# Layernorm statistics of a graph-attention kernel: VectorE's statistics operations for all eight pairs

## The chip, the cores and the metric

The kernel runs on all 8 cores of one Trainium2 chip (two dies of four cores). Each core works on its own eighth of the batches and holds all weights; the cores exchange nothing. The time is that of the device in microseconds, on the slowest core; lower is better.

## The reference

For 128 graphs of 64 nodes with 512 features (x) and an adjacency matrix (adj) it computes one layer of masked attention with 16 heads of 32 features, and a layernorm without scale or shift over the sum with x:

```
q = heads(x @ Wq + bq); k = heads(x @ Wk + bk); v = heads(x @ Wv + bv)
scores = einsum('bhqd,bhkd->bhqk', q, k) / sqrt(32)
scores = where(adj[:, None] == 0, -inf, scores)
out = softmax(scores) @ v                       # per head, heads joined again
y = x + out @ Wo + bo
return (y - mean(y)) / sqrt(var(y) + 1e-5)      # over the 512 features of a node
```

## The kernel before, in words

**Tiling.** A core has 16 graphs, taken as 8 pairs of two graphs: a pair is 128 rows (2 times 64 nodes), one for each partition, by 512 columns. Two groups of four pairs share the projections to q and k. Every fp32 operand of a large matmul is split into a high and a low part, and three products (high by high, high by low, low by high) are summed in PSUM.

**Stages of a pair p.** TensorE projects q, k and v (`project_qk`, `project_v`, lines 790 to 811) and computes the scores (L823). VectorE adds the mask (L587) and finds each row's maximum (L593); GpSimd subtracts it (`shift`, L309); ScalarE takes the exponential (L437); VectorE sums the rows and takes the reciprocal (`sum_rows`, L597 and L599); GpSimd multiplies by it (`divide`, L316). VectorE transposes 32x32 blocks (`transpose_blocks`, L608), ScalarE copies the half of the blocks that stay in their partitions (`copy_diagonal`, L446), and SyncE moves the other half across partitions by four transfers of 64 KB (`transpose_across`, L242). TensorE multiplies these probabilities by the values (`attend`, L840). ScalarE copies the result out as the high part (`attention_hi`, L452), VectorE forms the low part (`attention_lo`, L614), and TensorE projects it to the output (`project_out`, L858, L859 and, for the low part, L862). VectorE adds the residual, to which GpSimd has added the bias long before (`add_residual`, L620).

**Layernorm of pairs 0 to 6, before.** The add of L620 also gives the sum of each row (an accumulator output). GpSimd makes minus the mean of it (`negate_mean`, L330), ScalarE squares the deviations with another accumulator (`sum_squares`, L458), GpSimd forms variance plus epsilon, raises it to the power -1/2 and multiplies the mean by it (`inverse_deviation`, L336 and L341; `scale_mean`, L346), ScalarE normalises (`normalise`, L464), and SyncE stores (`store`, L251).

**Layernorm of pair 7, before and after the same.** Its output projection comes in two halves of 256 columns. For each, VectorE adds the residual (L628) and runs the statistics operation (L631); then it aggregates (L635) and adds epsilon (L637), GpSimd takes the power (L341), VectorE normalises the two halves (L643), and each half has its store.

**What sets the order.** Each engine has its own list, written out by hand at the end of its block, and works through it in order; semaphores count finished steps, and a wait holds everything behind it on that engine. SyncE has one list as well, for all transfers named here. TensorE's list (lines 865 to 913) is unchanged: near the end it is `project_out(4)`, `attend(5)`, `project_v(6)`, `project_v(7)`, `attend(6)`, `project_out(5)`, `attend(7)`, `project_out(6)`, `project_out(7)`. `attend(p)` waits for the pair's four transfers and for its values. A job in one of four PSUM banks waits until the bank's last job has been read out (`bank_free`, lines 214 to 227), among others by `add_residual`. Two buffers serve the transposed probabilities, three the scores, four the values.

Of the kernel before, what the change touches and what calls it, by code (L numbers as in the profile page):

```python
# [5 lines left out]
def graph_attention_layernorm(nc, xT, adjP, bias_cols, x, Wq, Wk, Wv, Wo, bo, out):  # L6
# [35 lines left out]
    with ctx:  # L42
# [21 lines left out]
        resid = sb("resid", [P, PAIRS, D])  # L64
        bo_rows = sb("bo_rows", [P, D])
        bv_rows = sb("bv_rows", [P, D])
        deviations_sq = sb("deviations_sq", [P, D])
        biases = sb("biases", [P, 3, CH])
        bq_col, bk_col, bv_col = (biases[:, i, :] for i in range(3))
        no_edge = sb("no_edge", [P, PAIRS, NODES])  # L70
# [2 lines left out]
        row_inv = sb("row_inv", [P, SB, HEADS])  # L73
        stats = sb("stats", [P, 2, nc.vector.BN_STATS_DIM])
        mean_var = sb("mean_var", [P, 2])
        y_sum = sb("y_sum", [P, PAIRS])
        minus_mean = sb("minus_mean", [P, PAIRS])
        squares = sb("squares", [P, PAIRS])
        scaled_mean = sb("scaled_mean", [P, PAIRS])
        var_eps = sb("var_eps", [P, PAIRS])  # L80
        rstd = sb("rstd", [P, PAIRS])
# [68 lines left out]
        mean_var_ready = sem("mean_var_ready")  # L150
        var_eps_ready = sem("var_eps_ready")
        rstd_ready = sem("rstd_ready")
        minus_mean_ready = sem("minus_mean_ready")
        squares_ready = sem("squares_ready")
        scaled_mean_ready = sem("scaled_mean_ready")
        last_var_eps_ready = sem("last_var_eps_ready")
        last_normed = sem("last_normed")
# [71 lines left out]
        @block.sync  # L229
        def _(sp):  # L230
            def load_weight(n, W):
                for c in range(CH):
                    sp.dma_start(staged[n][:, c, :], W[c * P:(c + 1) * P, :]).then_inc(w_in[n][c], 16)

            def transpose_across(p):


                sp.wait_ge(diagonal_ready, p + 1)
                for b in range(2):
                    for qh, kh in ((0, 1), (1, 0)):  # L240
                        src, dst = b * NODES + qh * DH, b * NODES + kh * DH
                        sp.dma_start(probsT[p % 2][dst:dst + DH, qh], blocksT[p % 2][src:src + DH, kh]  # L242
                                     ).then_inc(probsT_in[p % 2], 16)

            def store(p):
                for i, cols in enumerate(out_parts(p)):
                    if p < LAST:
                        sp.wait_ge(normed, p + 1)
                    else:
                        sp.wait_ge(last_normed, i + 1)  # L250
                    sp.dma_start(out_v[p * P:(p + 1) * P, cols], resid[:, p, cols]).then_inc(stored, 16)  # L251

            for i, cols in enumerate(halves(GN)):
                sp.dma_start(x_raw[:, 0, 0, cols], xT[:, i, 0, :]
                             ).then_inc(x_second_half_in if i else x_first_in[0], 16)
            for c in range(1, CH):
                sp.dma_start(x_raw[:, 0, c, :].rearrange("p (g n) -> p g n", g=HG), xT[:, 0:HG, c, :]
                             ).then_inc(x_first_in[c], 16)
                sp.dma_start(staged["q"][:, c, :], Wq[c * P:(c + 1) * P, :]).then_inc(w_in["q"][c], 16)
            load_weight("k", Wk)  # L260
            for i in range(2):
                cs = slice(i * CH // 2, (i + 1) * CH // 2)
                for g in range(HG):
                    sp.dma_start(x_raw[:, 1, cs, g * HOST_GN:(g + 1) * HOST_GN], xT[:, HG + g, cs, :]
                                 ).then_inc(x_next_in[i], 16)
            sp.dma_start(adj_sb, adjP).then_inc(adj_in, 16)
            sp.wait_ge(w_lo_ready["q"], CH)
            load_weight("v", Wv)
            sp.wait_ge(x_lo_first, 2)
            sp.wait_ge(x_lo_ready, x_lo_count(0, CH - 1))  # L270
            load_weight("o", Wo)
            sp.dma_start(bo_rows[:], bo.partition_broadcast(P)).then_inc(bo_in, 16)
            for g in range(PAIRS // 2):
                sp.dma_start(resid[:, g * 2:(g + 1) * 2, :],
                             x_v[g * 2 * P:(g + 1) * 2 * P, :].rearrange("(t p) d -> p t d", p=P)
                             ).then_inc(resid_in[g], 16)
            for i in range(0, 4):
                transpose_across(i)
            store(0)
            transpose_across(4)  # L280
            transpose_across(5)
            store(1)
            transpose_across(6)
            store(2)
            transpose_across(7)
            for i in range(3, 8):
                store(i)
            sp.wait_ge(stored, 16 * (PAIRS + 1))

        @block.gpsimd  # L290
        def _(pool):
# [33 lines left out]
                nc.gpsimd.tensor_tensor(resid[:, p, :], resid[:, p, :], bo_rows[:],  # L325
                                        ALU.add).then_inc(resid_biased, 1)

            def negate_mean(p):
                pool.wait_ge(y_ready, p + 1)
                nc.gpsimd.tensor_scalar(minus_mean[:, p:p + 1], y_sum[:, p:p + 1], -1.0 / D, None,  # L330
                                        ALU.mult).then_inc(minus_mean_ready, 1)

            def inverse_deviation(p):
                if p < LAST:
                    pool.wait_ge(squares_ready, p + 1)
                    nc.gpsimd.tensor_scalar(var_eps[:, p:p + 1], squares[:, p:p + 1], 1.0 / D, EPS,  # L336
                                            ALU.mult, ALU.add).then_inc(var_eps_ready, 1)
                    pool.wait_ge(var_eps_ready, p + 1)
                else:
                    pool.wait_ge(last_var_eps_ready, 1)  # L340
                nc.gpsimd.tensor_tensor(rstd[:, p:p + 1], var_eps[:, p:p + 1], minus_half[:],  # L341
                                        ALU.pow).then_inc(rstd_ready, 1)

            def scale_mean(p):
                pool.wait_ge(rstd_ready, p + 1)
                nc.gpsimd.tensor_scalar(scaled_mean[:, p:p + 1], minus_mean[:, p:p + 1], rstd[:, p:p + 1], None,  # L346
                                        ALU.mult).then_inc(scaled_mean_ready, 1)

            nc.gpsimd.memset(minus_half[:], -0.5).then_inc(half_ready, 1)
            pool.wait_ge(half_ready, 1)  # L350
# [15 lines left out]
            shift(3)  # L366
            divide(3)
            shift(4)
            negate_mean(0)
            shift(5)  # L370
            divide(4)
            inverse_deviation(0)
            scale_mean(0)
            divide(5)
            shift(6)
            negate_mean(1)
            negate_mean(2)
            shift(7)
            inverse_deviation(1)
            scale_mean(1)  # L380
            divide(6)
            divide(7)
            inverse_deviation(2)
            scale_mean(2)
            negate_mean(3)
            negate_mean(4)
            inverse_deviation(3)
            scale_mean(3)
            inverse_deviation(4)
            scale_mean(4)  # L390
            negate_mean(5)
            inverse_deviation(5)
            scale_mean(5)
            negate_mean(6)
            inverse_deviation(6)
            scale_mean(6)
            inverse_deviation(7)
# [2 lines left out]
        def _(act):  # L400
# [50 lines left out]
                wait(act, projected, p - 1)  # L451
                nc.scalar.copy(oT_hi[:, p % 2], attention_psum(p)).then_inc(oT_hi_ready, 1)  # L452

            def sum_squares(p):

                act.wait_ge(minus_mean_ready, p + 1)
                wait(act, squares_ready, p)
                nc.scalar.activation(deviations_sq[:], resid[:, p, :], ACT.Square, bias=minus_mean[:, p:p + 1],  # L458
                                     accum_out=squares[:, p:p + 1]).then_inc(squares_ready, 1)

            def normalise(p):

                act.wait_ge(scaled_mean_ready, p + 1)
# [48 lines left out]
            attention_hi(1)  # L512
            copy_diagonal(3)
            exponential(4)
            sum_squares(0)
            attention_hi(2)
            exponential(5)
            normalise(0)
            copy_diagonal(4)
            attention_hi(3)  # L520
            copy_diagonal(5)
            exponential(6)
            attention_hi(4)
            sum_squares(1)
            sum_squares(2)
            exponential(7)
            normalise(1)
            copy_diagonal(6)
            attention_hi(5)
            normalise(2)  # L530
            copy_diagonal(7)
            sum_squares(3)
            sum_squares(4)
            normalise(3)
            attention_hi(6)
            normalise(4)
            attention_hi(7)
            sum_squares(5)
            normalise(5)
            sum_squares(6)  # L540
            normalise(6)

        @block.vector
        def _(dve):
# [72 lines left out]
            def add_residual(p):  # L617
                dve.wait_ge(projected, p + 1)
                dve.wait_ge(resid_biased, p + 1)
                nc.vector.scalar_tensor_tensor(resid[:, p, :], ps_p[bank_of(("o", p))][:], 1.0, resid[:, p, :],  # L620
                                               ALU.mult, ALU.add, accum_out=y_sum[:, p:p + 1]).then_inc(y_ready, 1)

            def last_statistics(part):

# [79 lines left out]
            attention_lo(4)  # L704
            sum_rows(6)
            add_residual(3)
            sum_rows(7)
            v_to_sbuf(5)
            transpose_blocks(6)
            add_residual(4)  # L710
            transpose_blocks(7)
            attention_lo(5)
            v_to_sbuf(6)
            v_to_sbuf(7)
            attention_lo(6)
            add_residual(5)
            attention_lo(7)
            add_residual(6)
            last_statistics(0)
            last_statistics(1)  # L720
            last_variance()
# [227 lines left out]
```

## Time and profile before

| | us |
|---|---|
| median of 3 runs | 118.52 (118.46 to 120.21) |
| the profiled execution | 118.43 |
| its span, first to last instruction, slowest core (core 7) | 116.9 (cores 115.3 to 116.9) |
| TensorE matmul busy | 110.2 (94%) |
| VectorE busy | 73.6 (63%) |
| ScalarE busy | 57.7 (49%) |
| GpSimd busy | 52.8 (45%) |
| mean granted TensorE clock, die 0, die 1 | 0.996, 0.995 |

All times in the rows are microseconds from the start of the span of core 7, durations in the groups by line are nanoseconds where marked so. Busy shares overlap between engines, so they don't add up to the span. Two neighbouring operations on one engine can overlap by some hundredths of a microsecond, so the distance of two starts is a little shorter than the duration shown.

### The profile page before, as it was taken

The numbers are of one execution on the slowest core, as the hardware profiler recorded it, in microseconds if no ns is written. First come the engines' busy times: TensorE is split into PE (matmuls) and PEld (weight loads), VectorE is DVE, ScalarE is ACT, GpSimd is POOL, SyncE is SP. The second block draws the span as 40 slices with busy tenths as digits, with TensorE's granted clock in tenths as the row PEclk, the third lists the DMA queues.
The fourth block names the chain that finished last, engine by engine and source line by source line (L and its number), as shares of the span: only waits on it lengthen the run. The fifth ranks groups of instructions, "written<-read, shape, count | busy, mean of one in ns | idle before, by whom it ended". The sixth has DMA issues, their size and how long they took to land.

```text
span 116.9 us, 3327 instructions; the slowest of 8 cores (115.3 to 116.9 us)
## 1 busy us (share of the span) xinstructions
PE 110.2 (94%) x1442; PEld 87.8 (75%) x1442; DVE 73.6 (63%) x103; ACT 57.7 (49%) x88; POOL 52.8 (45%) x61
## 2 busy tenths in 40 slices
PE   7899999999999999999999999999999999999910
PEld 2499887888877888787887788787878878778910
DVE  0426680397538949481985999899898974233551
ACT  4434665998622452536335038533396269334520
POOL 0350000000199999915561391954819972403240
PEclk9999999999999999999999999999999999999998
DMA  2989999998960000123002101104221204540213
GB/s 63 244 237 313 300 295 365 269 231 186 296 257 8 0 0 0 36 61 88 6 0 53 48 6 45 51 0 133 52 50 46 93 19 129 165 147 0 90 48 132
DMA packets 8862, 13.32 MB, mean 114 GB/s; under 512 B 1296, under 2 KB 3600, under 8 KB 8848
## 3 DMA queue, kind: packets, MB, share of 16 engines
q1 hardware_dynamic: 8560, 12.85, 38.1%
q10 hardware_dynamic: 288, 0.27, 0.8%
q8 instruction: 11, 0.18, 0.7%
q14 instruction: 3, 0.02, 0.1%
HBM read 8.92 MB, written 2.10 MB: 94 GB/s over the span
## 4 chain that ended last, share of the span: by engine, by line
PE 89%; DMA 3%; issue 2%; ACT 1%; POOL 1%; POOLq 1%; DVE 0%; DVEq 0%
PE ps_rest L729 14%; PE ps_rest L730 12%; PE ps_rest L731 12%; PE ps_rest L858 6%; PE ps_s L823 6%; PE ps_rest L859 6%; PE ps_rest L862 5%; PE ps_rest L840 5%; PE ps_s L729 3%; PE ps_s L731 3%; PE ps_s L730 3%; DMA x_raw<-in_xT 3%; PE ps_rest L760 2%; PE ps_rest L764 2%; PE ps_rest L768 2%
## 5 line engine op out<-in xcount | busy, mean ns | idle before, releaser
L325 POOL TENSOR_TENSOR resid<-resid,bo_rows 128x512 f32<-128x512 f32 x8 | 10.1, 1288 | 24.2 <-DMA resid<-in_x 24.2
L858 PE MATMUL ps_rest<-wo_hi,oT_hi 128*128 128x512 f32 (+1 forms) x36 | 13.5, 383 | 0.0
L859 PE MATMUL ps_rest<-wo_lo,oT_hi 128*128 128x512 f32 (+1 forms) x36 | 13.0, 368 | 0.0
L729 PE MATMUL ps_rest<-wv_hi,x_hi 128*128 128x512 f32 x32 | 12.8, 400 | 0.0
L730 PE MATMUL ps_rest<-wv_lo,x_hi 128*128 128x512 f32 x32 | 12.5, 390 | 0.0
L731 PE MATMUL ps_rest<-wv_hi,x_lo 128*128 128x512 f32 x32 | 12.5, 389 | 0.0
L446 ACT COPY w_stage<-w_stage 128x1024 f32<-128x1024 f32 x8 | 8.4, 1046 | 7.1 <-DVE w_stage L608 7.1
L316 POOL TENSOR_TENSOR x_raw<-x_raw,row_inv 128x1024 f32<-128x1024 f32 x5 | 9.5, 1906 | 5.2 <-DVE row_inv L599 5.2
L309 POOL TENSOR_TENSOR x_raw<-x_raw,row_max 128x1024 f32<-128x1024 f32 x5 | 9.5, 1905 | 4.3 <-DVE row_max L593 4.3
L452 ACT CAST oT_hi<-ps_rest 128x512 fp32r<-128x512 f32 x8 | 4.7, 588 | 12.2 <-PE ps_rest L840 12.1
L428 ACT ACTIVATE qT<-ps_rest,biases 128x512 f32<-128x512 f32 x8 | 5.3, 691 | 9.7 <-PE ps_rest L731 8.4
L575 DVE TENSOR_TENSOR v_sb<-ps_rest,bv_rows 128x512 f32<-128x512 f32 x8 | 5.4, 681 | 6.9 <-PE ps_rest L731 6.8
L862 PE MATMUL ps_rest<-wo_hi,oT_lo 128*128 128x512 f32 (+1 forms) x36 | 8.8, 366 | 0.0
L464 ACT ACTIVATE resid<-resid,scaled_mean,rstd 128x512 f32<-128x512 f32 x7 | 5.7, 816 | 5.4 <-POOL scaled_mean L346 5.4
L597 DVE TENSOR_REDUCE row_sum<-x_raw 128x16 f32<-128x1024 f32 x5 | 6.1, 1213 | 3.6 <-ACT x_raw L437 3.6
L858 PEld LDWEIGHTS ps_rest<-wo_hi,oT_hi 128*128 128x128 f32 x36 | 6.8, 188 | 1.4
L620 DVE SCALAR_TENSOR_TENSOR resid<-ps_rest,resid 128x512 f32<-128x512 f32 x7 | 4.8, 689 | 4.6 <-PE ps_rest L862 4.6
L316 POOL TENSOR_TENSOR scores<-scores,row_inv 128x1024 f32<-128x1024 f32 x3 | 5.7, 1904 | 4.4 <-DVE row_inv L599 4.4
L840 PEld LDWEIGHTS ps_rest<-w_stage,v_sb 64*32 64x32 f32 x512 | 5.6, 105 | 2.8 <-issue 2.8
L859 PEld LDWEIGHTS ps_rest<-wo_lo,oT_hi 128*128 128x128 f32 x36 | 6.8, 189 | 1.0
L823 PEld LDWEIGHTS ps_s<-kT,qT 32*64 32x64 f32 x512 | 6.2, 130 | 1.8 <-issue 1.4
L608 DVE STREAM_TRANSPOSE w_stage<-x_raw 128x1024 f32<-128x1024 f32 x5 | 6.2, 1238 | 1.9 <-POOL x_raw L316 1.9
(87 smaller groups left out, 266.1 us busy)
## 6 DMA issues: line engine op xcount, KB each, us to landing
resid<-in_x SPq DMA_DIRECT2D x4, 512.0 KB, 13.8
w_stage<-w_stage SPq DMA_DIRECT2D x32, 64.0 KB, 2.0
x_raw<-in_xT SPq DMA_DIRECT2D x7, 256.0 KB, 7.9
out<-resid SPq DMA_DIRECT2D x7, 256.0 KB, 2.1
w_stage<-in_Wk SPq DMA_DIRECT2D x4, 256.0 KB, 8.9
w_stage<-in_Wv SPq DMA_DIRECT2D x4, 256.0 KB, 7.0
x_raw<-in_Wo SPq DMA_DIRECT2D x4, 256.0 KB, 8.0
w_stage<-in_Wq SPq DMA_DIRECT2D x3, 256.0 KB, 7.4
```

Of the source, the lines that this page charges most:

```text
L309: nc.gpsimd.tensor_tensor(scores[p % SB], scores[p % SB], row_max[:, p % SB, :].unsqueeze(2).to_broadcast([P, HEADS, NODES]), ALU.subtract ...
L316: nc.gpsimd.tensor_tensor(scores[p % SB], scores[p % SB], row_inv[:, p % SB, :].unsqueeze(2).to_broadcast([P, HEADS, NODES]), ALU.mult).th ...
L325: nc.gpsimd.tensor_tensor(resid[:, p, :], resid[:, p, :], bo_rows[:], ALU.add).then_inc(resid_biased, 1)
L446: nc.scalar.copy(probsT[p % 2], blocksT[p % 2]).then_inc(diagonal_ready, 1)
L729: nc.tensor.matmul(dst, l_hi, r_hi, start=c == 0, stop=False)
L730: nc.tensor.matmul(dst, l_hi, r_lo, start=False, stop=False)
L731: return nc.tensor.matmul(dst, l_lo, r_hi, start=False, stop=c == CH - 1)
L823: last = nc.tensor.matmul(ps_s[b * NODES:(b + 1) * NODES, r, c * NODES:(c + 1) * NODES], qT[rows, p // GP, c, batch_tokens(p, b)], kT[rows ...
L840: last = nc.tensor.matmul(ps_p[attention_banks(p)[b]][r * DH:(r + 1) * DH, c * NODES:(c + 1) * NODES], v_sb[rows, p % VB, h * DH:(h + 1) * ...
L858: nc.tensor.matmul(bank, hi[:, c], w_hi["o"][:, c, cols], start=c == 0, stop=False)
L859: nc.tensor.matmul(bank, hi[:, c], w_lo["o"][:, c, cols], start=False, stop=False)
L862: last = nc.tensor.matmul(bank, lo[:, c], w_hi["o"][:, c, cols], start=False, stop=c == CH - 1)
```

## The change

For pairs 0 to 6 the row sum, the negated mean and the squares go, with their tiles and semaphores. VectorE's add becomes a plain one; a new function `statistics(p)` on VectorE runs the statistics operation over the pair's 512 columns and the aggregation to mean and variance. GpSimd adds epsilon to that variance, takes the power, and forms minus mean times inverse deviation in one operation from two factors. The four lists are rearranged:

```
-            for i in range(0, 4):
+            for i in range(0, 6):
                 transpose_across(i)
             store(0)
-            transpose_across(4)
-            transpose_across(5)
+            transpose_across(6)
             store(1)
-            transpose_across(6)
-            store(2)
             transpose_across(7)
-            for i in range(3, 8):
+            for i in range(2, 8):
                 store(i)
...
-                    pool.wait_ge(squares_ready, p + 1)
-                    nc.gpsimd.tensor_scalar(var_eps[:, p:p + 1], squares[:, p:p + 1], 1.0 / D, EPS,
-                                            ALU.mult, ALU.add).then_inc(var_eps_ready, 1)
+                    pool.wait_ge(pair_mean_var_ready, p + 1)
+                    nc.gpsimd.tensor_scalar(var_eps[:, p:p + 1], pair_mean_var[:, p, 1:2], EPS, None,
+                                            ALU.add).then_inc(var_eps_ready, 1)
...
-                nc.gpsimd.tensor_scalar(scaled_mean[:, p:p + 1], minus_mean[:, p:p + 1], rstd[:, p:p + 1], None,
-                                        ALU.mult).then_inc(scaled_mean_ready, 1)
+                nc.gpsimd.tensor_scalar(scaled_mean[:, p:p + 1], pair_mean_var[:, p, 0:1], rstd[:, p:p + 1], -1.0,
+                                        ALU.mult, ALU.mult).then_inc(scaled_mean_ready, 1)
...
             shift(4)
-            negate_mean(0)
             shift(5)
             divide(4)
+            divide(5)
+            shift(6)
+            shift(7)
+            divide(6)
             inverse_deviation(0)
             scale_mean(0)
-            divide(5)
-            shift(6)
-            negate_mean(1)
-            negate_mean(2)
-            shift(7)
+            divide(7)
             inverse_deviation(1)
             scale_mean(1)
-            divide(6)
-            divide(7)
             inverse_deviation(2)
             scale_mean(2)
...
             exponential(4)
-            sum_squares(0)
             attention_hi(2)
             exponential(5)
-            normalise(0)
             copy_diagonal(4)
             attention_hi(3)
             copy_diagonal(5)
             exponential(6)
             attention_hi(4)
-            sum_squares(1)
-            sum_squares(2)
             exponential(7)
-            normalise(1)
+            normalise(0)
             copy_diagonal(6)
             attention_hi(5)
-            normalise(2)
+            normalise(1)
             copy_diagonal(7)
-            sum_squares(3)
-            sum_squares(4)
-            normalise(3)
             attention_hi(6)
-            normalise(4)
+            for i in range(2, 5):
+                normalise(i)
             attention_hi(7)
-            sum_squares(5)
             normalise(5)
-            sum_squares(6)
             normalise(6)
...
-                nc.vector.scalar_tensor_tensor(resid[:, p, :], ps_p[bank_of(("o", p))][:], 1.0, resid[:, p, :],
-                                               ALU.mult, ALU.add, accum_out=y_sum[:, p:p + 1]).then_inc(y_ready, 1)
+                nc.vector.tensor_tensor(resid[:, p, :], ps_p[bank_of(("o", p))][:], resid[:, p, :],
+                                        ALU.add).then_inc(y_ready, 1)
+
+            def statistics(p):
+                dve.wait_ge(y_ready, p + 1)
+                wait(dve, pair_mean_var_ready, p)
+                nc.vector.bn_stats(pair_stats[:], resid[:, p, :]).then_inc(pair_stats_ready, 1)
+                dve.wait_ge(pair_stats_ready, p + 1)
+                nc.vector.bn_aggr(pair_mean_var[:, p, :], pair_stats[:]).then_inc(pair_mean_var_ready, 1)
...
             add_residual(3)
-            sum_rows(7)
+            statistics(0)
             v_to_sbuf(5)
             transpose_blocks(6)
+            sum_rows(7)
             add_residual(4)
+            statistics(1)
+            attention_lo(5)
             transpose_blocks(7)
-            attention_lo(5)
             v_to_sbuf(6)
+            statistics(2)
+            statistics(3)
             v_to_sbuf(7)
             attention_lo(6)
+            statistics(4)
             add_residual(5)
+            statistics(5)
             attention_lo(7)
             add_residual(6)
+            statistics(6)
             last_statistics(0)
```

## Rows read from the trace of the kernel before

**Rows 1.** The page: busy time, granted clock by slice, chain that ended last.

```profile
PE 110.2 (94%) x1442; PEld 87.8 (75%) x1442; DVE 73.6 (63%) x103; ACT 57.7 (49%) x88; POOL 52.8 (45%) x61
...
PEclk9999999999999999999999999999999999999998
...
PE 89%; DMA 3%; issue 2%; ACT 1%; POOL 1%; POOLq 1%; DVE 0%; DVEq 0%
```

**Rows 2.** Waits: engine, line, releaser, us in total, times, longest.

```profile
PE ps_rest L866 <- PEq L926: 0.8, 1, 0.8
...
PE ps_rest L743 <- ACT wq_hi L417: 0.5, 1, 0.5
```

**Rows 3.** Groups by line: busy us, mean ns of one, idle before.

```profile
L597 DVE TENSOR_REDUCE row_sum<-x_raw 128x16 f32<-128x1024 f32 x5 | 6.1, 1213 | 3.6 <-ACT x_raw L437 3.6
...
L620 DVE SCALAR_TENSOR_TENSOR resid<-ps_rest,resid 128x512 f32<-128x512 f32 x7 | 4.8, 689 | 4.6 <-PE ps_rest L862 4.6
...
L631 DVE BATCH_NORM_STATS2 stats<-resid 128x6 f32<-128x256 f32 x2 | 0.9, 428 | 0.1
...
L635 DVE BATCH_NORM_AGGREGATE mean_var<-stats 128x2 f32<-128x12 f32 x1 | 0.2, 208 | 0.0
```

**Rows 4.** Timeline of TensorE: start, us, line, operation.

```profile
103.86 1.08 PE L862 MATMUL ps_rest<-wo_hi,oT_lo 128*128 128x512 f32 x4
...
104.87 0.86 PE L840 MATMUL ps_rest<-w_stage,v_sb 64*32 64x64 f32 x64
...
109.51 0.64 PE L862 MATMUL ps_rest<-wo_hi,oT_lo 128*128 128x256 f32 x4
...
110.95 0.64 PE L862 MATMUL ps_rest<-wo_hi,oT_lo 128*128 128x256 f32 x4
```

**Rows 5.** Timeline of VectorE, with idle time before and its releaser.

```profile
89.27 0.69 DVE L620 SCALAR_TENSOR_TENSOR resid<-ps_rest,resid 128x512 f32<-128x512 f32 x1
...
91.70 0.25 DVE L599 RECIPROCAL row_inv<-row_sum 128x16 f32<-128x16 f32 x1
...
92.00 0.69 DVE L575 TENSOR_TENSOR v_sb<-ps_rest,bv_rows 128x512 f32<-128x512 f32 x1
...
92.61 1.25 DVE L608 STREAM_TRANSPOSE w_stage<-scores 128x1024 f32<-128x1024 f32 x1
...
95.33 1.24 DVE L608 STREAM_TRANSPOSE w_stage<-x_raw 128x1024 f32<-128x1024 f32 x1
...
101.21 0.69 DVE L575 TENSOR_TENSOR v_sb<-ps_rest,bv_rows 128x512 f32<-128x512 f32 x1 [2.03 <-PE ps_rest L731]
...
108.75 0.69 DVE L620 SCALAR_TENSOR_TENSOR resid<-ps_rest,resid 128x512 f32<-128x512 f32 x1 [1.67 <-PE ps_rest L862]
...
110.19 0.42 DVE L628 TENSOR_TENSOR resid<-ps_rest,resid 128x256 f32<-128x256 f32 x1 [0.74 <-PE ps_rest L862]
...
111.62 0.42 DVE L628 TENSOR_TENSOR resid<-ps_rest,resid 128x256 f32<-128x256 f32 x1 [0.55 <-PE ps_rest L862]
```

**Rows 6.** Timeline of ScalarE.

```profile
95.99 0.82 ACT L464 ACTIVATE resid<-resid,scaled_mean,rstd 128x512 f32<-128x512 f32 x1
...
96.70 1.04 ACT L446 COPY w_stage<-w_stage 128x1024 f32<-128x1024 f32 x1
...
105.77 0.59 ACT L452 CAST oT_hi<-ps_rest 128x512 fp32r<-128x512 f32 x1 [2.47 <-PE ps_rest L840]
```

**Rows 7.** Timeline of GpSimd.

```profile
92.46 1.91 POOL L316 TENSOR_TENSOR x_raw<-x_raw,row_inv 128x1024 f32<-128x1024 f32 x1
...
94.45 0.19 POOL L336 TENSOR_SCALAR var_eps<-squares 128x1 f32<-128x1 f32 x1
```

**Rows 8.** SyncE's queue at pair 7's transfers; then line L242 as a whole.

```profile
98.50 2.37 SPq L242 DMA_DIRECT2D w_stage<-w_stage  x4
...
L242 SPq DMA_DIRECT2D w_stage<-w_stage x32: 507/576/1743, 47.7 to 100.3; - x32
...
DMA to landing us min/median/max: 1.9/2.0/3.3
```

More of the change, by code:

```diff
@@ L66, in graph_attention_layernorm @@
         bv_rows = sb("bv_rows", [P, D])
-        deviations_sq = sb("deviations_sq", [P, D])
         biases = sb("biases", [P, 3, CH])
@@ L75, in graph_attention_layernorm @@
         mean_var = sb("mean_var", [P, 2])
-        y_sum = sb("y_sum", [P, PAIRS])
-        minus_mean = sb("minus_mean", [P, PAIRS])
-        squares = sb("squares", [P, PAIRS])
+        pair_stats = sb("pair_stats", [P, nc.vector.BN_STATS_DIM])
+        pair_mean_var = sb("pair_mean_var", [P, PAIRS, 2])
         scaled_mean = sb("scaled_mean", [P, PAIRS])
@@ L152, in graph_attention_layernorm @@
         rstd_ready = sem("rstd_ready")
-        minus_mean_ready = sem("minus_mean_ready")
-        squares_ready = sem("squares_ready")
+        pair_stats_ready = sem("pair_stats_ready")
+        pair_mean_var_ready = sem("pair_mean_var_ready")
         scaled_mean_ready = sem("scaled_mean_ready")
@@ L326, in add_output_bias @@
                                         ALU.add).then_inc(resid_biased, 1)
[L328 to L331, printed above, removed]
             def inverse_deviation(p):
                 if p < LAST:
-                    pool.wait_ge(squares_ready, p + 1)
-                    nc.gpsimd.tensor_scalar(var_eps[:, p:p + 1], squares[:, p:p + 1], 1.0 / D, EPS,
-                                            ALU.mult, ALU.add).then_inc(var_eps_ready, 1)
+                    pool.wait_ge(pair_mean_var_ready, p + 1)
+                    nc.gpsimd.tensor_scalar(var_eps[:, p:p + 1], pair_mean_var[:, p, 1:2], EPS, None,
+                                            ALU.add).then_inc(var_eps_ready, 1)
                     pool.wait_ge(var_eps_ready, p + 1)
@@ L368, in _ @@
             shift(4)
-            negate_mean(0)
             shift(5)
             divide(4)
+            divide(5)
+            shift(6)
+            shift(7)
+            divide(6)
             inverse_deviation(0)
             scale_mean(0)
-            divide(5)
-            shift(6)
-            negate_mean(1)
-            negate_mean(2)
-            shift(7)
+            divide(7)
             inverse_deviation(1)
             scale_mean(1)
-            divide(6)
-            divide(7)
             inverse_deviation(2)
             scale_mean(2)
-            negate_mean(3)
-            negate_mean(4)
             inverse_deviation(3)
@@ L390, in _ @@
             scale_mean(4)
-            negate_mean(5)
             inverse_deviation(5)
             scale_mean(5)
-            negate_mean(6)
             inverse_deviation(6)
@@ L452, in attention_hi @@
                 nc.scalar.copy(oT_hi[:, p % 2], attention_psum(p)).then_inc(oT_hi_ready, 1)
[L454 to L459, printed above, removed]
             def normalise(p):
```

## The prediction

> **What bounds the kernel now.** First the page: TensorE is busy 94% of the span, at nine tenths of its clock or more in all but the last of the 40 slices, and the chain that ended last is TensorE for 89% of its length [rows 1]. Then the list of waits: TensorE's matmuls waited only for the start of the program (0.8 us) and for the first weights (0.5 us) [rows 2]. So from about 5 us until its last matmul, at 110.95 + 0.64 = 111.6 us [rows 4], TensorE never stands still for another engine. What follows is a chain of small steps (last add, statistics, inverse deviation, normalising, two half stores) up to 116.9 us. The profiled execution took 118.43 us, so 1.5 us lie outside its span, and it stands 0.1 us below the median of 118.52 us. A change to the statistics can move the time in two ways only: it delays something for which TensorE or that last chain waits, or it shortens the last chain.
>
> **What is removed.** For pairs 0 to 6: ScalarE's seven squares with their accumulator reads, VectorE's seven accumulator reads, and GpSimd's seven negated means. None of them lies ahead of a matmul that waits [rows 2], and pair 7 in the last chain never used them. Worth nothing: 0.0 us.
>
> **What is added.** Seven times one statistics operation over 512 columns and one aggregation on VectorE. The aggregation has a row, 208 ns, for an input twice as long [rows 3]. The statistics over 512 columns have none. Over 256 they take 428 ns [rows 3], and an add over 256 takes 0.42 us [rows 5] where the add over 512 takes 689 ns [rows 3]; the two kinds agree at 256, so I take 0.69 us. It can't be under 0.43 us (half the columns), and the upper bound is 1.21 us, a reduction that reads 1024 columns [rows 3]. With 0.04 us between dependent steps a call of statistics is 0.69 + 0.04 + 0.21 = 0.94 us (0.7 to 1.5), and seven are 6.6 us on an engine that is busy 73.6 of 116.9 us. The replaced add keeps its 0.69 us. The Trainium skill, VectorE: DVE Perf Modes, section "The TRN2 errata", gives (N+151)/0.96 ns for an fp32 tensor_tensor; as an estimate that makes 0.69 us for 512 columns too, and the fixed part is what it holds against splitting work into more instructions. The trace agrees at 256 columns (424 by the formula, 428 measured). The same page's table of cycles, 58 + FD, would give an estimate of 0.59 us; the 428 ns row speaks for the larger figure.
>
> **Pair 7's probabilities, the step that is moved nearest to the path.** Up to 92 us VectorE's order is the same but for the first statistics: they follow the add of pair 3 (89.27 + 0.69), end at 90.9, and the values of pair 5, next in the list, can't be copied before 92.00 anyhow [rows 5], as TensorE ends them then; so they cost nothing, and at 1.5 us per call they would still end at 91.5. If that cover were gone, the transpose of pair 6 would start later by what is missing. Then:
> - The row sums of pair 7, whose reciprocal ran at 91.70, now stand behind the transpose of pair 6 (92.61) [rows 5]: transpose 1.16 us to the next start, sums 1.21 + 0.04 [rows 3], reciprocal 0.25: ready at 95.27 instead of 91.95.
> - GpSimd's division of pair 7, before at 92.46 for 1.91 us [rows 7], starts at 95.36 and ends at 97.27. The work put ahead of it (pair 0's inverse deviation and scaled mean; pair 2's ran from 94.45 [rows 7] to 95.69, so 1.24 us) is done by 92.7.
> - On VectorE the add of pair 4 starts at 95.2, statistics 1 end at 96.85, the low part of pair 5's attention takes 0.6, and the transpose of pair 7 starts at 97.45 instead of 95.33 [rows 5]; it ends 1.25 us later, at 98.7.
> - ScalarE: ahead of the diagonal copy of pair 7 stands the normalising of pair 1. Its scaled mean comes 1.99 + 1.24 = 3.23 us after the start of the division (94.45 - 92.46 [rows 7], and the 1.24 us), at 98.6. Normalising takes 0.71 us to the next start, so the copy starts at 99.33 instead of 96.70 and ends at 100.37 instead of 97.74 [rows 6].
> - SyncE: the store of pair 1 goes out at 99.5 (its normalising ends 0.1 us before) and is issued within 0.6 us, the time of one issue [rows 8], ahead of the copy's end. The four transfers of pair 7 are issued from 100.4 (before: 98.50, held up then by the store of pair 2). The last of four starts 2.37 - 0.57 = 1.8 us later, and lands 2.0 us after its issue [rows 8]: 104.2 us.
> - TensorE starts the attention of pair 7 at 104.87 [rows 4]. Slack 0.67 us, where it was 104.87 - 98.50 - 3.8 = 2.6 us.
>
> Hidden, then, but thinly. Bounds: with statistics at 1.21 us the transpose of pair 7 starts 0.5 us later, ends at 99.2, and the copy still waits for ScalarE: no change. With the row's extremes for transfers (one issue of 1.74 instead of 0.58, a landing of 3.3 instead of 2.0 [rows 8]) the landing is at 104.2 + 1.2 + 1.3 = 106.7, a stall of 1.8 us. I take 0, because in the group of pair 7 itself issues and landings were the median ones.
>
> **The rest of the order.** The values of pair 6 are copied out at 98.6 (before 98.49), statistics 2 and 3 end at 101.1, just before the values of pair 7 can be read at 101.21 [rows 5]. The low part of pair 6's attention is then done at 103.3 as before and wanted at 103.86 [rows 4]. At 1.5 us per call, with the transpose 0.5 us late, statistics 3 end at 102.7 and the low part at 104.0: 0.1 to 0.2 us of stall. Statistics 4 end at 104.2, their normalising runs on ScalarE from 105.5 to 106.25, and the high part of pair 7's attention behind it starts then instead of 105.77 [rows 6]. Its low part is done at 107.5 and wanted at 109.51 [rows 4]: covered by 2.0 us. Stores of pairs 0 to 5 go out later but all by 109; nobody waits for them but the end.
>
> **The last chain.** Pair 6's add starts at 108.75 [rows 5] and ends at 109.44; statistics 6 end at 110.4, so the first half of pair 7 is added at 110.42 instead of 110.19, and its statistics end at 111.3. The second half can't be added before 111.62 [rows 5], as TensorE ends then: 0.3 us of cover. At 1.21 us per statistics operation the second add would start at 111.84, 0.22 us late. From there on nothing is changed. GpSimd's last inverse deviation is not held either: pair 6's is done at 111.8 and pair 7's is wanted at 113.0.
>
> Sum: 118.43 + 0 + 0 + 0 = 118.43 us, and against the median 118.5 us. Predicted: **118.5 us**, chance 0.70, own range 118.1 to 118.9 (repeats before lay 0.1 us apart but for one).
>
> **Rivals.**
> - *Transfers of pair 7 land late* (slower). Place: SyncE's queue behind the longer route row sums, division, normalising, copy. It decides once the landing slips by over 0.67 us; every microsecond beyond is paid in full, as TensorE has nothing else to do. For it: the longest issue and landing among 32 [rows 8]; against it: the median ones. One long issue and a landing 0.5 us longer give 1.2 + 0.5 - 0.67 = 1.0 us, 119.5 us; both extremes give 120.3 us. Chance 0.20, most of it between 118.8 and 119.5. The store of pair 1 is in flight beside these transfers, as pair 2's was before.
> - *VectorE decides in the last chain* (slower). Statistics 6 push the last add once the statistics operation takes over 1.0 us. At its upper bound that is 0.22 us, and the low part of pair 6 adds up to 0.2 us: 118.9 us. Against it: 428 ns for 256 columns. Chance 0.05.
> - *A gain* (faster). Fewer instructions and less traffic by ScalarE and GpSimd would have to speed up TensorE's own stream or the last chain, 5.3 us long after the last matmul. The granted clock is already nine tenths or more [rows 1], and no step of that chain is shortened; at most the store of pair 6, now 0.2 us earlier, frees the queue ahead of the last two: 118.2 us. Chance 0.05.
>
> **Range and chances.** 118.0 to 119.5 us: it takes in the first case, the gain, the last chain and most of the late landings; about 0.1 is left out above and little below. Differences under 2% (2.4 us) can't be told from no change. Slower by that much needs a landing 3.0 us late, beyond both extremes together: 0.03. Faster by that much needs half the last chain gone: 0.01. Within: 0.96.
>
> **What would show it.** Right: statistics operations near 0.69 us; the reciprocal of pair 7 at about 95.0, its diagonal copy at about 99.3, its transfers from 100.4; attention of pair 7 at 104.9 with no wait in front; the first half's last add at 110.4, the second's still at 111.6. Wrong: a TensorE wait for the transposed probabilities ahead of the attention of pair 6 or 7, a statistics operation over 1.0 us, or a last matmul later than 111.6 us by more than cores differ.

## The result: 1.2% slower, all of it behind the last issue

Over 20 runs each the changed kernel took 120.06 us (median) and the kernel before 118.59 us. The ratio is 1.0120 (95% interval 1.0098 to 1.0142); runs in which the cores of one die were visibly slower are left out of this ratio and of all below. So it is 1.4 us slower, within the 2%, but above the stated range of 118.0 to 119.5 us. The profiled execution took 119.56 us.

These are lines of the page of the changed kernel: its span, the busy times, and the shares of the chain that ended last.

```profile
span 118.1 us, 3313 instructions; the slowest of 8 cores (116.0 to 118.1 us)
...
PE 109.0 (92%) x1442; PEld 86.3 (73%) x1442; DVE 79.7 (68%) x110; ACT 52.0 (44%) x74; POOL 50.9 (43%) x54
...
PE 84%; DMA 5%; DVE 2%; issue 2%; SPq 1%; POOL 1%; ACT 1%; POOLq 1%; DVEq 0%
```

VectorE has 6.1 us more and ScalarE 5.7 us less, as the change says. The span grew by 1.2 us. The waits of TensorE in the changed kernel (engine, line, releaser, us in total, times, longest) show where it did not grow:

```profile
PE ps_rest L742 <- ACT wq_hi L400: 0.8, 1, 0.8
PE ps_rest L848 <- PEq L908: 0.8, 1, 0.8
PE ps_rest L725 <- ACT wq_hi L400: 0.3, 1, 0.3
```

The waits are for the start of the program and for the first weights, as in [rows 2], and for nothing else. On this core the program got under way some 0.6 us earlier than in the execution of before, and everything after it comes 0.6 us earlier too. These are the timelines of VectorE, ScalarE, SyncE and TensorE in the changed kernel, at the places that the prediction named:

```profile
94.36 0.25 DVE L567 RECIPROCAL row_inv<-row_sum 128x16 f32<-128x16 f32 x1
...
96.70 1.25 DVE L576 STREAM_TRANSPOSE w_stage<-x_raw 128x1024 f32<-128x1024 f32 x1 [0.16 <-POOL x_raw L311]
...
98.69 1.03 ACT L429 COPY w_stage<-w_stage 128x1024 f32<-128x1024 f32 x1
...
99.75 2.37 SPq L240 DMA_DIRECT2D w_stage<-w_stage  x4
...
104.26 0.86 PE L822 MATMUL ps_rest<-w_stage,v_sb 64*32 64x64 f32 x64
...
109.69 0.40 DVE L603 TENSOR_TENSOR resid<-ps_rest,resid 128x256 f32<-128x256 f32 x1
...
111.01 0.42 DVE L603 TENSOR_TENSOR resid<-ps_rest,resid 128x256 f32<-128x256 f32 x1 [0.45 <-PE ps_rest L844]
...
112.99 0.73 DVE L618 TENSOR_SCALAR resid<-resid,mean_var,rstd 128x256 f32<-128x256 f32 x2 [0.67 <-POOL rstd L331]
```

The last normalising ends at 113.72 us (before: 114.37), and SyncE issues the last half store at 113.81. Up to there the changed kernel lost nothing. Then SyncE waits for the stores to land. This is SyncE's wait behind its last issue, first of the kernel before, then of the changed one:

```profile
SPq L42 <- DMA out<-resid: 1.4, 1, 1.4
```

```profile
SPq L42 <- DMA out<-resid: 3.2, 1, 3.2
```

That is 1.8 us more behind the last issue. As everything ahead of it came 0.6 us earlier on this core, its span grew by the difference, 1.2 us. The transfers of both tails tell why (landing is the time from a transfer's issue until its semaphore tells that it is complete). Before, window 113.9 to 116.9 us of core 7 (queue: packets, MB, share of 16 engines; then the issues with their us to landing):

```profile
q1 hardware_dynamic: 378, 0.41, 39.2%
issues: line engine op xcount, KB each, median us to landing
out<-resid SPq DMA_DIRECT2D x2, 128.0 KB, 1.8
```

The changed kernel, window 113.9 to 118.1 us of core 7:

```profile
q1 hardware_dynamic: 288, 0.26, 18.5%
q14 instruction: 1, 0.01, 2.9%
issues: line engine op xcount, KB each, median us to landing
out<-resid SPq DMA_DIRECT2D x1, 128.0 KB, 3.6
```

A packet of queue q14 flies beside the last half store: a fetch of instructions, 8 KB. Its 2.9% of 16 engines over 4.2 us are 1.9 us on one DMA engine, and the record of this transfer has it in flight from 114.28 to 116.22 us. These are the packets of the two half stores that start from 114.28 to 115.3 us, from 115.3 to 116.2 us and from 116.2 to 117.2 us on core 7:

```profile
DMA packets 263, 0.24 MB, mean 234 GB/s; under 512 B 30, under 2 KB 263, under 8 KB 263
DMA packets 0, 0.00 MB, mean 0 GB/s; under 512 B 0, under 2 KB 0, under 8 KB 0
DMA packets 18, 0.02 MB, mean 16 GB/s; under 512 B 2, under 2 KB 18, under 8 KB 18
```

The two half stores have 288 packets, which makes 18 for each of 16 engines. By 115.3 us all but 18 have started. Those, one engine's share, start only at 116.21 us, as the fetch ends, and run one after the other until 117.07 us. So the fetch held up one engine's part of the stores, and the last half store, complete only with its last packet, landed after 3.6 instead of 1.8 us. In the kernel before the same kind of packet came at 91 us, and no other packet started from 91 to 92 us. This is its row in that window:

```profile
q14 instruction: 1, 0.01, 2.5%
```

### The profile page after: what moved, and what is told of

It is laid out like the page before. It is cut to its first block, busy times and chain, and to the rows that moved or that the text cites. A ratio compares the mean times of both kernels' runs of the same rounds, so it can differ in the third digit from the quotient of the medians.

```text
span 118.1 us, 3313 instructions; the slowest of 8 cores (116.0 to 118.1 us)
## 1 busy us (share of the span) xinstructions
PE 109.0 (92%) x1442; PEld 86.3 (73%) x1442; DVE 79.7 (68%) x110; ACT 52.0 (44%) x74; POOL 50.9 (43%) x54
## 4 chain that ended last, share of the span: by engine, by line
PE 84%; DMA 5%; DVE 2%; issue 2%; SPq 1%; POOL 1%; ACT 1%; POOLq 1%; DVEq 0%
PE ps_rest L711 14%; PE ps_rest L712 12%; PE ps_rest L713 12%; PE ps_rest L840 6%; PE ps_s L805 6%; DMA w_stage<-in_Wq 5%; PE ps_rest L841 5%; PE ps_rest L844 5%; PE ps_rest L822 5%; PE ps_s L711 3%; PE ps_s L713 3%; PE ps_s L712 3%; PE ps_rest L742 3%; PE ps_rest L746 2%; PE ps_rest L750 2%
## 5 line engine op out<-in xcount | busy, mean ns | idle before, releaser
L420 ACT ACTIVATE x_raw<-x_raw 128x1024 f32<-128x1024 f32 x5 | 5.3, 1061 | 5.5 <-POOL x_raw L304 5.5
```

## The experiments

Theories: **fetch** (an engine's list of instructions got shorter or longer, the fetch of a part of it moved into the tail, and the last half store shares a DMA engine with it); **stores** (the stores of pairs 2 to 6, now close together, hold up the last one); and for the rest of the change, whether the slack of 0.7 us at pair 7's transfers is real. GpSimd's list has 74 instructions before and 67 after the change, ScalarE's 116 and 96, VectorE's 139 and 152 (accumulator reads and waits counted; the traces of core 7 show one or two fewer of each, with the same differences). A met wait, which the edits below add, is a wait for a semaphore that has long reached its value: an instruction more that holds nothing up.

**The changed kernel again**, no edit. 

> The changed kernel itself, as the measure for the others of this call. Fetch theory: the 1.2% come from the last half store alone, which lands 2.1 to 3.6 us after its issue instead of 1.9, because an 8 KB instruction fetch runs on a DMA engine at about 114.3 us (before the change it ran at 91.4 us); so the last matmul ends at 111.0 to 111.6 us as before, the time is 119.4 to 120 us and the fetch is seen there again. Store theory: the stores of pairs 2 to 6 now follow each other within 10 us and hold up the last one through the memory; same time, but the late landing would not depend on where the fetch is.

Measured: 1.0109 (1.0076 to 1.0142), median 120.0 us, the top of what was expected. The fetch starts at 113.8 to 114.8 us on the eight cores and the last half store lands 2.0 to 3.5 us after its issue.

**ScalarE's list as long as before.** 

> The changed kernel with 20 instructions more in ScalarE's list (waits that are already met, ahead of the first exponential, where ScalarE has time), so that the list is as long as before the change. If ScalarE's instruction stream makes the late fetch, it moves away from the last store (to about 91 us) and the time falls to 118.4 to 118.7 us. If another engine's does, or the store theory holds, nothing moves: 119.4 to 120 us.

```diff
+            for _ in range(40):      # 20 instructions, two waits each
+                act.wait_ge(biases_in, 16)
             exponential(0)
```

Measured: 1.0056 (1.0006 to 1.0107). One of two fetches that had come near 63 us now comes at 38 us, so that one is ScalarE's; the late one stays at 114 us and the last landing takes 2.0 to 3.5 us. So the late fetch is not ScalarE's. The ratio is lower than that of the changed kernel, but the intervals overlap; whether the 20 waits gain anything isn't shown.

**GpSimd's list as long as before.** 

> The changed kernel with 7 met waits more in GpSimd's list, ahead of its first bias add, where it idles 24 us; the list is then as long as before the change. If GpSimd's stream makes the late fetch, it moves away and the time falls to 118.4 to 118.7 us; else 119.4 to 120 us.

```diff
+            for _ in range(14):      # 7 instructions, two waits each
+                pool.wait_ge(half_ready, 1)
             for i in range(0, 4):
                 add_output_bias(i)
```

Measured: 0.9998 (0.9953 to 1.0042), the loss is gone, within that interval. SyncE's last wait and the window 113.5 to 116.1 us of core 7 of this kernel:

```profile
SPq L42 <- DMA out<-resid: 1.4, 1, 1.4
```

```profile
q1 hardware_dynamic: 288, 0.26, 29.6%
issues: line engine op xcount, KB each, median us to landing
out<-resid SPq DMA_DIRECT2D x2, 128.0 KB, 1.8
```

No q14 packet is left there; it came at 91.1 to 92.0 us. The stores stand in the same order and start at the same times, within 0.2 us on core 7, as in the changed kernel, so the store theory falls: the same stores land in 1.8 us.

**VectorE's list as long as after the change**, in the kernel before. 

> The kernel before with 13 met waits more in VectorE's list, ahead of the marking of missing edges, where it waits 3 us; the list is then as long as after the change. If VectorE's longer stream makes the late fetch, this kernel gets it as well, at 114 us, and its time rises to 119.4 to 120 us with no other part of the change. If not, or by the store theory, it stays at 118.5 us.

```diff
+            for _ in range(26):      # 13 instructions, two waits each
+                dve.wait_ge(wq_hi_rest, 1)
             mark_missing_edges()
```

Measured: 1.0012 (0.9973 to 1.0051); the second fetch near 63 us moved to 47 us, none came late. So it is not VectorE's either.

**The kernel before with GpSimd's list cut to 67.** 

> The kernel before without the seven products of mean and inverse deviation on GpSimd (the normalising of pairs 0 to 6 adds minus the mean itself, so its values are shifted; nothing else differs). GpSimd's list then has 67 instructions, as after the change, and nothing of the change is in it. Fetch theory with GpSimd as its owner: the fetch that was at 91.4 us comes at about 114.3 us, beside the last half store, which then lands 2.0 to 3.6 us after its issue, and the time rises by 0.8 to 1.5 us, to 119.3 to 120.0 us. Any theory that blames the statistics, the moved stores or VectorE: 118.5 us, or a little less, as seven operations are gone.

```diff
-            scale_mean(0)            # and the six others
...
-                act.wait_ge(scaled_mean_ready, p + 1)
-                nc.scalar.activation(resid[:, p, :], resid[:, p, :], ACT.Identity, bias=scaled_mean[:, p:p + 1],
+                act.wait_ge(rstd_ready, p + 1)
+                nc.scalar.activation(resid[:, p, :], resid[:, p, :], ACT.Identity, bias=minus_mean[:, p:p + 1],
```

This run gave no ratio. Its fetch was in the tail on all eight cores, 0.3 us behind the last issue, as expected. But it took only 0.4 to 0.8 us there, and the last half store landed after 1.9 to 2.3 us, less than expected: the fetch in the tail makes the loss possible, and its size goes with how long the fetch takes. Once more: 

> Once more the kernel before without the seven products of mean and inverse deviation (67 instructions in GpSimd's list; the normalised values of pairs 0 to 6 are shifted), for an interval of its time, which the first look did not give. There its fetch came 0.3 us after the last half store's issue, as in the changed kernel, but the store landed after 1.9 to 2.3 us only. If the place of the fetch alone sets the price, the time is 119.3 to 120.0 us and landings of 2.1 to 3.6 us are seen; if the changed kernel has something more that makes the shared transfer slow, the time is 118.4 to 118.9 us.

Measured: 1.0089 (1.0053 to 1.0125), median 119.9 us, within what the fetch theory expected. So a kernel that does less, and has nothing of the change, is about as slow as the changed one, which on the same chip had 1.0086 (1.0052 to 1.0119). This is the window 113.7 to 117.8 us of its core 2, with SyncE's last wait behind:

```profile
q1 hardware_dynamic: 288, 0.26, 19.3%
q14 instruction: 1, 0.01, 2.8%
issues: line engine op xcount, KB each, median us to landing
out<-resid SPq DMA_DIRECT2D x2, 128.0 KB, 2.7
```

```profile
SPq L42 <- DMA out<-resid: 2.9, 1, 2.9
```

The 2.7 is the median of two issues; the last of them landed 3.4 us after its issue. (Core 0 of this execution ended last, at 118.5 us, because its last matmul ended at 113.0 us, 1.4 us or more later than on the others; its last half store landed after 2.0 us.)

**How the place goes by the count.** With 3 instructions more: 

> The changed kernel with 3 met waits more in GpSimd's list, 70 instructions. If the place of the fetch follows the count smoothly, it comes between 92 and 114 us and the time is 118.4 to 118.8 us; if there is an edge between 67 and 74 instructions, it is at either end, 91 or 114 us, and the time at 118.6 or at 119.8 us.

Its fetch came at 96.4 to 97.8 us, between the two ends, and the last half store landed after 1.8 to 2.0 us.

This run gave no ratio, the next one did: 

> The changed kernel with 3 met waits in GpSimd's list once more, for an interval. Its fetch came at 97 us and its last half store landed in 1.8 to 2.0 us. Fetch theory: a ratio of 0.998 to 1.002 to the kernel before. If the changed kernel pays for something beside the place of the fetch, over 1.003.

The changed kernel beside it: 

> The changed kernel, as the measure beside the two others on this chip: 1.009 to 1.014 of the kernel before, landing of the last half store 2.0 to 3.6 us after its issue, the fetch at 114.3 us.

With 1 more: 

> The changed kernel with 1 met wait more in GpSimd's list, 68 instructions. With 7 the fetch came at 91.6 and with 3 at 97.0 us, four GpSimd operations later. If it moves on by one operation for each instruction less, it comes at about 99.5 us here and the time is 118.5 us; if 68 is still beyond the edge, it comes at 114 us and the time is 119.6 to 120 us.

With 7 behind the last operation: 

> The changed kernel with the 7 met waits behind GpSimd's last operation. Nothing ahead of it moves. If the fetch goes by the length of the whole list, it is back at about 91 us and the time is 118.4 to 118.8 us; if it goes by the instructions ahead of the point at which it is made, it stays at 114 us and the time at 119.6 to 120.0 us.

The edits are that of the 7 above with other counts, or with the same waits placed behind `inverse_deviation(7)`. Here are all of these kernels in one table. The fetch and the last landing are read from the transfer records of the eight cores; three cores on which the last matmul ended 1.4 us or more later than on the others are left out of the fetch's range, core 0 of "before, GpSimd -7" and cores 6 and 7 of "changed, GpSimd +1":

```
kernel                         GpSimd instr.  fetch starts, us  last landing, us  ratio (95%)
before                         74              89.7 to  91.4    1.8 to 1.9        1
before, VectorE +13            74              90.5 to  91.7    1.8 to 2.0        1.0012 (0.9973 to 1.0051)
before, GpSimd -7              67             113.9 to 114.9    2.0 to 3.4        1.0089 (1.0053 to 1.0125)
changed, first series          67             113.6 to 114.9    2.1 to 3.6        1.0120 (1.0098 to 1.0142)
changed, again                 67             113.8 to 114.8    2.0 to 3.5        1.0109 (1.0076 to 1.0142)
changed, third                 67             113.9 to 115.0    2.0 to 3.6        1.0086 (1.0052 to 1.0119)
changed, ScalarE +20           67             113.9 to 115.1    2.0 to 3.5        1.0056 (1.0006 to 1.0107)
changed, GpSimd +1             68              98.5 to  99.7    1.8 to 2.0        0.9979 (0.9948 to 1.0009)
changed, GpSimd +3             70              96.9 to  98.2    1.8 to 2.2        0.9997 (0.9955 to 1.0039)
changed, GpSimd +7             74              91.1 to  92.0    1.8 to 1.9        0.9998 (0.9953 to 1.0042)
changed, GpSimd +7 at the end  74             113.0 to 114.2    1.8 to 2.7        1.0096 (1.0052 to 1.014)
```

The third series of the changed kernel, 1.0086, is just below the 1.009 to 1.014 expected. The median of the eight cores' spans, averaged over the runs, tells the same as the ratios, which go by the slowest core: 116.5 to 116.6 us in the kernel before and with 1, 3 or 7 waits early in the list, 117.4 to 117.7 us with 67 instructions. The last row, measured beside a kernel before of 116.0 us, has 116.5 us; it rests on three runs, with times of 119.0 to 119.7 us where 119.6 to 120.0 were expected, and its fetch starts between 0.3 us before and 0.1 us behind the last issue, where that of the changed kernel starts 0.3 to 0.5 us behind.

What counts is the number of instructions ahead, not the length of the list: seven waits behind the last operation leave the fetch in the tail. From 74 to 70 to 68 it moves on by about one operation of GpSimd for each instruction less. The step from 68 to 67 moves it from 99 to 114 us, behind GpSimd's last operation; that one jump does not follow the same rule, and why isn't settled here. What it costs is settled: one instruction less, and the ratio on the same chip is 1.0086 instead of 0.9979, which is about 1.3 us.

The landing goes with the time that the fetch itself takes. The eight cores of the third series of the changed kernel, from the same records:

```
fetch took, us     0.52  0.57  0.58  0.61  0.79  0.89  1.84  1.97
last landing, us   1.95  2.40  2.02  2.18  2.44  2.67  3.37  3.60
```

Alone (at 91 us) a fetch took 0.3 to 0.6 us. In the tail it shares its engine with the store's packets, it can take longer itself, and they wait for it. The slowest core decides: in five of the six profiled executions with 67 instructions, two to four of the eight cores had a fetch of over 1.3 us, and in the sixth, the one without a ratio, none had. What makes one fetch in the tail long and another short isn't shown.

**Pair 7's transfers late by force.** 

> The changed kernel with the 7 waits early in GpSimd's list (so the fetch is out of the tail), and the store of pair 2 ahead of the four transfers of pair 7, which then start at about 103.2 instead of 99.6 us. The rival of the prediction, put to the test by force: with a slack of 0.7 us TensorE stands still for 2.9 us ahead of the attention of pair 7 and the time is 121.4 us. If the slack is larger than worked out, the rise is smaller by as much.

```diff
             store(1)
-            transpose_across(7)
-            for i in range(2, 8):
+            store(2)
+            transpose_across(7)
+            for i in range(3, 8):
                 store(i)
```

(The 7 waits early in GpSimd's list are in as well.) Measured: 1.0362 (1.027 to 1.0455), three runs of 122.4 to 122.8 us, 4.3 us more than the kernel before where 2.9 were expected. TensorE's waits (first row), and in windows of core 4, the slowest, its busy time, those of the other engines, and the granted clock (the 1.00, 0.95, 0.50, 0.69 behind the busy times):

```profile
PE ps_rest L825 <- DMA w_stage<-w_stage: 2.6, 1, 2.6
```

```profile
104.00:107.00 3.00, 0.92 (x4) 0.40 (x3) 1.67 (x4) 0.81 (x1) 1.28 (x5) 1.00 0.58 172
107.00:109.00 2.00, 1.45 (x67) 1.21 (x68) 0.00 (x0) 0.56 (x2) 0.82 (x2) 0.95 0.76 275
109.00:111.00 2.00, 2.00 (x6) 1.61 (x5) 0.69 (x1) 0.74 (x2) 0.00 (x0) 0.50 0.20 75
111.00:113.00 2.00, 2.00 (x8) 1.58 (x8) 0.02 (x1) 0.00 (x0) 0.00 (x0) 0.69 0.15 56
```

On core 4 the transfers started at 103.68 instead of 100.47 us, 3.2 us late, and the stall was 2.6 us: the slack was 0.6 us, close to the 0.7 worked out. But TensorE stood still from 104.9 to 107.5 us, and from about 108.8 us on it ran at half its clock, 1.2 GHz, for over 3 us. From the start of the attention of pair 7 to the start of the last four matmuls it took 115.17 - 107.55 = 7.6 us, against 111.04 - 104.97 = 6.1 us with the transfers in time. That is another 1.5 us, and 2.6 + 1.5 = 4.1 us is nearly all of the 4.3. The clock fell on five of the eight cores. On cores 0, 3 and 7 the same stall of 2.6 us was followed by the full clock, that stretch took 6.0 to 6.1 us, and the spans were 118.7 to 119.2 us instead of 119.9 to 121.1. This is core 0:

```profile
109.00:111.00 2.00, 2.00 (x13) 1.73 (x12) 0.40 (x1) 0.00 (x0) 0.00 (x0) 1.00 0.35 129
```

So the 1.5 us are those of the clock. The Trainium skill, TensorE: Matmul & The Clock Gate, section "What's actually happening", has activity release a throttle that gives half the clock; the trace agrees on the five cores, with 0.50 behind the stall. Why three cores kept the full clock isn't shown.

## Why the prediction was wrong, point by point

- **What is removed, worth 0.0.** Right for the engines' time, wrong as a sum: the seven negated means were also seven places in GpSimd's list. What was priced were durations; the instructions themselves, as bytes to be fetched, were not: 67 instead of 74 of them moved a fetch from 91 to 114 us. This is the step that failed, together with the next.
- **The last chain: "From there on nothing is changed".** The steps did hold: second add at 111.01, last issue at 113.81, both 0.6 us earlier as the whole execution was. The landing of the last half store, not written out as a term at all, was taken as it had been, 1.8 us. It measured 2.1 to 3.6 us over the cores, and SyncE's last wait on core 7 rose from 1.4 to 3.2 us.
- **What is added.** Right: statistics over 512 columns were put at 0.69 us, the aggregation at 0.21. The groups of the changed kernel by line (busy us, mean ns of one) show:

```profile
L594 DVE BATCH_NORM_STATS2 pair_stats<-resid 128x6 f32<-128x512 f32 x7 | 4.8, 687 | 0.2
...
L596 DVE BATCH_NORM_AGGREGATE pair_mean_var<-pair_stats 128x2 f32<-128x6 f32 x7 | 1.3, 182 | 0.2
```

- **Pair 7's probabilities.** Right, step for step: taking off 0.6 us, reciprocal, transpose, copy and transfers were expected from 94.4, 96.9, 98.7 and 99.8 us and came at 94.36, 96.70, 98.69 and 99.75. The last transfer was issued at 101.5 and landed 2.0 us later, 0.7 us ahead of the matmuls at 104.26.
- **The rest of the order.** Right: TensorE has no wait.
- **The rivals.** "Transfers of pair 7 land late" did not happen. Its price, "every microsecond beyond is paid in full", was too low where it was forced: on the slowest core a stall of 2.6 us cost 4.1 us, as the clock fell behind it. "VectorE decides in the last chain" did not happen either. The gain did not come: without the fetch in the tail the changed kernel is at 0.9979 to 0.9998 of the kernel before, no difference that these runs can tell.
- **Own test in the prediction.** "A last matmul later than 111.6" and "a TensorE wait" were to show it wrong. Neither came, nor a statistics operation over 1.0 us; what proved it wrong was a wait that it did not name, SyncE's for its last store.

So the forecast of the compute was met, and the forecast of the time failed on the place of an instruction fetch. The new order of VectorE, ScalarE and SyncE costs nothing that the runs can tell; the seven instructions less on GpSimd cost the 1.2%, as adding them back to the change and taking seven from the kernel before both show.

## What to carry to other kernels

In this kernel, instructions added or taken ahead of a fetch moved it on GpSimd, on ScalarE and on VectorE, and the fetches are transfers on the same DMA engines as the data. Read where the instruction queues' packets lie, before and after, whenever a transfer that somebody waits for (the last store above all) is within a microsecond or two of one; if the landing of the last store has grown and nothing ahead of its issue has, add one or a few met waits early in the list of the engine that fetches, and see whether the packet moves. Look at where it moves to as well: with one wait it came beside the store of pair 1 and the transfers of pair 7, where on one core it took 1.4 us; TensorE had no wait from it. And write the landing of the last store out as a term of its own, like any other step of the last chain.

## What the runs showed of the hardware

- An instruction fetch of 8 KB took 0.3 to 0.6 us alone (at 91 us) and 0.5 to 2.0 us beside the last store of the changed kernel; the store's landing grew from 1.8 us by up to 1.8 us. The Trainium skill, Runtime: NRT & Kernel Launch, section "Instruction fetch mechanics", has each engine's sequencer fetch its next page by its own DMA queue and calls the cost of crossing a page mostly hidden. Here the cost is hidden for the fetches at 38 to 99 us, and not for the one at 114 us, which costs about 1%. On the queue the trace differs: the fetches that moved with GpSimd's, ScalarE's and VectorE's lists all stand under q14.
- Seven waits that were already met decided over 1.1% of the time (0.9998 instead of 1.0109 on the same chip); one alone did as much (68 instead of 67: 0.9979 instead of 1.0086).
- A stall of 2.6 us on TensorE was followed on five of eight cores by over 3 us at half the clock, worth 1.5 us on the slowest; on three it was not.
- The instruction packets of 16 KB on queue q8 are most likely TensorE's, which has by far the most instructions. On core 7 of the kernel before, the four issues of pair transfers (L242) that took 1.0 to 1.7 us instead of 0.58 us, at 49.6, 63.9, 86.5 and 96.8 us, each began within 0.3 us of such a fetch (49.6, 63.7, 86.3, 96.6 us). The longest issue by which the prediction bounded its rival is one of them.
